# GpSimd sums exponentials of heads 4 to 7, and guesses of reciprocals sit in other places

## The chip, the cores and the metric

The kernel runs on one core of a Trainium2 chip. The metric is the device time of one execution in microseconds (us), lower is better. Engines are called by their names or by their short forms in the profile: TensorE (PE; PEld is its weight load), VectorE (DVE), ScalarE (ACT), GpSimd (POOL), SyncE (SP, which only issues transfers here).

## The reference

Sixteen images of 256 channels by 1024 positions pass two layers in float32. Cut to what matters:

```python
# layer 0: transformer block over the 1024 positions, 8 heads of 32
x_ln = layer_norm(x_flat, g1, beta1)
q, k, v = split(x_ln @ w_qkv.T)
attn = softmax(q @ k.T * 32 ** -0.5)        # per head, 1024 x 1024
y = x_flat + (attn @ v) @ w_proj.T + b_proj
y = y + relu(layer_norm(y, g2, beta2) @ w1.T + b1) @ w2.T + b2
# layer 1: one head of 32 over the same positions, x is y
f, g, h = wf @ x + bf, wg @ x + bg, wh @ x + bh
x0 = h @ softmax(f.T @ g).T
out = (wv @ x0 + bv) * gamma + x
```

## The kernel before, in words

The program is five instruction streams written by hand, one for each engine, with semaphores between them. The loop over images is unrolled (plans START, LOOP for 14 images, LAST, then FINISH for what is left of the last image). Layer 0's attention of an image is 32 steps: steps 0 to 15 are for heads 0 to 3 (g = 0), steps 16 to 31 for heads 4 to 7 (g = 1). A step takes one block of 512 queries (n) and one tile of 128 keys (kt), so within a group n is 0 for eight steps and then 1 for eight steps. In each step:

- TensorE makes four score tiles of 128x512 (`head_scores`, L650, one for each head j) into three PSUM banks in turn. Score j of a step waits until ScalarE has read the bank three scores earlier.
- ScalarE turns each into exponentials in `pr` (`head_exp`, L902). `pr` holds the exponentials of two steps.
- TensorE then runs `step_pv` for the step before: four matmuls exponentials times values (L672, a row each of two passes, so eight instructions in the profile) and four matmuls of `ones` times the same exponentials (L675), which sum them up over the keys: the denominators of the softmax.
- Between these, TensorE makes score tiles of the next image, or of this image's other heads, into a ring of three banks (L614). VectorE takes their row maxima (L1156), which the next attention subtracts. `SPREAD` says how many there are in each step: (0, 0, 4, 5, 5, 6, 5, 5, 4, 3, 4, 4, 3, 4, 3, 3) for steps 16 to 31. The order in a step is score, score, ring, score, ring, score, ring, `step_pv`, ring.

After each eight steps ScalarE copies numerators and denominators out of PSUM (`sums_copy`, L916), and makes a first guess of the reciprocal as exp(-ln(sum)) (`den_recip`, L924 and L926). VectorE improves it by a Newton step and divides in three instructions (`quotient`, parts 0 to 2, L1243, L1246 and L1250, each with two operands in SBUF). ScalarE rounds the quotient (`quot_split`, L933), and VectorE makes the rest (`quotient_lo`, L1255, called "heads" in the table `QUOTIENTS`). The projection of the first query block stands at the end of step 27 and needs the heads of (g, n) = (1, 0).

Layer 1's quotient of the image before is made in steps 0 to 3 of the next: `copy_att` (L887), then four VectorE reciprocals of 64x128 (L1135), two quotients (L1140), then `x0_split_hi` on ScalarE (L893).

GpSimd does parts of the layer norms: those of the next image (`first_norm`) in steps 3 to 14, and for the second norm of this image a sum of the inputs (L476) and a sum of the squares (L482) around steps 28 and 30. SyncE loads the image's x a second time into `xin` for the residual sum (L425), and reads it at the projection (L1192).

## Time and profile before

| what | value |
|---|---|
| median of 3 runs | 4064.27 us (4063.75 to 4064.32) |
| the profiled execution, its own time | 4061.78 us |
| its span (first to last instruction) | 4059.8 us |
| mean granted clock of TensorE, share of full speed | 0.978 |
| PE busy | 3845.4 us |
| DVE busy | 2527.1 us |
| ACT busy | 2098.9 us |
| POOL busy | 429.5 us |

The profiled execution is read as follows: the busy time of an engine is the time in which it had an instruction running. The 2.0 us between its span and its own time lie outside the recorded instructions.

### The profile page before, as it was taken

What the parts mean: (1) busy time and instruction counts of PE and PEld (TensorE: products, weight loads), DVE (VectorE), ACT (ScalarE), POOL (GpSimd) and SP (SyncE); (2) the same over time, 40 slices, a digit from 0 to 9 for tenths busy, and PEclk for the clock granted to TensorE, in tenths of its full rate; (3) what the DMA queues carried; (4) which work ended last, traced back from release to release, by engine and by line L of the source; (5) the groups of instructions that cost most, each with busy time, mean ns of one, the idle gap of its engine ahead of it and who ended that gap; (6) DMA issues with size and microseconds to landing.
All of it is one profiled execution on the core that took longest, in us unless ns stands there. A gap on an engine that the chain in (4) does not pass through costs nothing.

```text
span 4059.8 us, 51297 instructions
## 1 busy us (share of the span) xinstructions
PE 3845.4 (95%) x19892; PEld 2112.4 (52%) x19892; DVE 2527.1 (62%) x3730; ACT 2098.9 (52%) x3377; POOL 429.5 (11%) x330
## 2 busy tenths in 40 slices
PE   3899999999999999999999999999999999999987
PEld 3446464464645546464464645546464464645534
DVE  2765766657666565766657666565766657666534
ACT  1254655546465454655546455454655546455463
POOL 2110202001020110201001020110202001020000
PEclk9799999999999999999999999999999999999998
DMA  2211201112020211101112021211101111021100
GB/s 66 61 32 45 50 22 42 32 45 50 22 53 22 63 32 45 50 22 42 32 45 50 22 51 24 63 32 45 50 22 42 32 45 50 22 51 25 52 1 11
DMA packets 55202, 158.54 MB, mean 39 GB/s; under 512 B 14800, under 2 KB 17584, under 8 KB 54960
## 3 DMA queue, kind: packets, MB, share of 16 engines
q1 hardware_dynamic: 54960, 155.26, 14.5%
q8 instruction: 158, 2.59, 0.3%
q14 instruction: 84, 0.69, 0.1%
HBM read 36.91 MB, written 16.78 MB: 13 GB/s over the span
## 4 chain that ended last, share of the span: by engine, by line
PE 81%; DVE 10%; ACT 4%; issue 2%; POOL 1%; DMA 0%; SPq 0%; ACTq 0%; DVEq 0%
PE lin L561 13%; PE lin L672 12%; PE lin L675 10%; PE lin L650 10%; PE maxp L614 10%; PE lin L694 9%; DVE mx L1156 6%; PE lin L614 4%; PE maxp L561 3%; PE lin L813 3%; PE lin L580 2%; ACT pr L902 2%; PE lin L658 2%; DVE sq L1135 1%; PE maxp L622 1%
## 5 line engine op out<-in xcount | busy, mean ns | idle before, releaser
L902 ACT ACTIVATE pr<-lin 128x512 f32<-128x512 f32 x2048 | 1075.3, 602 | 799.9 <-PE lin L650 797.5
L1156 DVE TENSOR_REDUCE mx<-maxp 128x1 f32<-128x512 f32 x1680 | 1103.3, 684 | 516.8 <-PE maxp L614 513.2
L650 PE MATMUL lin<-qs,ks 97*128 97x512 f32 x2048 | 779.9, 428 | 64.5 <-ACT pr L902 59.2
L614 PE MATMUL maxp<-ks,qs 96*128 96x512 f32 x1680 | 731.4, 456 | 36.9 <-DVE mx L1156 29.9
L1156 DVE TENSOR_REDUCE mx<-lin 128x1 f32<-128x512 f32 x624 | 425.0, 681 | 218.2 <-PE lin L614 215.9
L650 PEld LDWEIGHTS lin<-qs,ks 97*128 97x128 f32 x2048 | 383.8, 190 | 331.4 <-ACT pr L902 212.4
L672 PE MATMUL lin<-pr,vals 128*32 128x512 f32 x4096 | 549.1, 608 | 0.0
L675 PE MATMUL lin<-pr,ones 128*32 128x512 f32 x4096 | 539.5, 599 | 0.0
L614 PEld LDWEIGHTS maxp<-ks,qs 96*128 96x128 f32 x1680 | 322.9, 196 | 411.0 <-DVE mx L1156 313.1
L561 PE MATMUL lin<-act,w_s 128*128 128x512 f32 x1536 | 377.6, 400 | 3.4 <-DVE act L1228 3.4
L561 PEld LDWEIGHTS lin<-act,w_s 128*128 128x128 f32 x1536 | 287.9, 188 | 82.0 <-issue 13.1
L694 PE MATMUL lin<-ks,w_s 128*128 128x512 f32 x1024 | 328.4, 402 | 0.0
L675 PEld LDWEIGHTS lin<-pr,ones 128*32 128x32 f32 x4096 | 133.9, 111 | 309.3 <-issue 309.3
L1261 DVE TENSOR_TENSOR qs<-pr,ks 128x1024 fp32r<-128x1024 f32 x128 | 172.6, 1359 | 167.6 <-ACT ks L995 167.6
L614 PE MATMUL lin<-ks,qs 96*128 96x512 f32 x624 | 269.3, 432 | 0.0
L989 ACT ACTIVATE pr<-lin,bias 128x512 f32<-128x512 f32 x256 | 162.1, 685 | 178.9 <-PE lin L561 178.9
L476 POOL TENSOR_TENSOR sq<-y 128x512 f32<-128x512 f32 x32 | 55.7, 1740 | 1644.8 <-DVE y L1192 1644.8
L694 PEld LDWEIGHTS lin<-ks,w_s 128*128 128x128 f32 x1024 | 191.8, 188 | 51.9 <-issue 7.7
L694 PE MATMUL lin<-qs,w_s 128*128 128x512 f32 x512 | 201.9, 394 | 0.0
L614 PEld LDWEIGHTS lin<-ks,qs 96*128 96x128 f32 x624 | 117.9, 189 | 152.6 <-DVE mx L1156 105.6
L476 POOL TENSOR_TENSOR sq<-xc 128x512 f32<-128x512 f32 x32 | 40.8, 1275 | 1295.9 <-DVE sq L1140 1174.7
L910 ACT ACTIVATE pr<-lin 128x1024 f32<-128x1024 f32 x128 | 129.5, 1025 | 81.8 <-PE lin L658 81.7
(145 smaller groups left out, 3936.6 us busy)
## 6 DMA issues: line engine op xcount, KB each, us to landing
qs<-xc SPq DMA_DIRECT2D x192, 128.0 KB, 2.4
...
```

The lines of the kernel that those rows point to most:

```text
L561: last = pe.matmul(dst, w[:, a, t, cols], src[:, b, t, tok], start=i == 0, stop=i == len(products) - 1)
L614: last = pe.matmul(bank, q[:, t * P:t * P + P], k[:, columns(n)], start=True, stop=True)
L650: pe.matmul(score_banks[unit % 3], ks[0:NEG + 1, h, kt * P:kt * P + P], qs[0:NEG + 1, h, columns(n)], start=True, stop=True).then_inc(scor ...
L672: pe.matmul(att_o[j * DH:j * DH + DH, :], vals[:, kt, (G * g + j) * DH:(G * g + j + 1) * DH], probabilities(unit + j), start=kt == 0, stop ...
L675: last = pe.matmul(att_d[j * DH:j * DH + DH, :], ones[:, :], probabilities(unit + j), start=kt == 0, stop=kt == KT - 1)
L694: last = pe.matmul(pair(name)[:, m, :], w2_s[:, a, k, m * P:m * P + P], b[:, k, :], start=k == 0 and i == 0, stop=k == HT - 1 and i == 2)
L813: pe.matmul(att_o[n * DH:n * DH + DH, :], vals1[:, k, :], pr[:, k % 4, n, :], start=k == 0, stop=k == KT - 1)
L902: nc.scalar.activation(probabilities(unit), score_banks[unit % 3], ACT.Exp, scale=SCALE).then_inc(exp_done, 1)
L910: nc.scalar.activation(pr[:, kt % 4, :, :], lin[:, kt % 2, :, :], ACT.Exp).then_inc(exp_done, 1)
L989: nc.scalar.activation(hid32[:, e, :], pair(f"up{n}_{j}")[:, e, :], ACT.Relu, bias=bias[:, B_FFN + 2 * j + e:B_FFN + 2 * j + e + 1]).then_ ...
L1156: V.tensor_reduce(mx[:, n, item:item + 1], bank, AX.X, ALU.max).then_inc(ring_read, 1)
L1261: V.tensor_tensor(hid_lo[:, 2 * j:2 * j + 2, :], pr[:, j, :, :], hid_hi[:, 2 * j:2 * j + 2, :].bitcast(F32), ALU.subtract).then_inc(hid_sp ...
```

## The change

Five things are edited.

1. In the steps of heads 4 to 7, GpSimd adds up the exponentials of some key tiles in place (`add_exps`): tiles 1, 2, 3 and tiles 4, 5, 6 for n = 0, tiles 1, 2 and tiles 4, 5 for n = 1. TensorE leaves out the denominators' matmuls of these tiles and makes one set of four for each sum, in the step of the tile behind it, after waiting on `exps_added`.
2. `pr` holds three steps instead of two. Which slot a tile takes is written out in `slot`, and a ScalarE exponential waits until the tile before it in its slot has been multiplied and added. `xin` goes; x is loaded into `y`, as soon as `y` has been stacked.
3. The guess of the reciprocal is cut into its logarithm and its exponential, with places of their own, and VectorE's quotients and heads of steps 18 to 20 and 25 to 26 move to 17 and 18, and to 26 and 27. `quot_split` of (1, 0) moves from the middle of step 26 to its end.
4. Layer 1's four reciprocals become a guess by ScalarE (`x0_first_guess`, a logarithm and an exponential of 64x512, behind step 0) and two VectorE instructions of 64x512.
5. The temporary of the last guess of an image lies in `xc` instead of `y`.

```diff
     ITEMS = G * KT
+    SUMMED = [((1, 2, 3), (4, 5, 6)), ((1, 2), (4, 5))]
+    SUMS = G * sum(len(tiles) - 1 for n in range(NCH) for tiles in SUMMED[n])
...
-    PREVIOUS = {1: [("x0 reciprocal", i, 0) for i in range(3)],
-                2: [("x0 reciprocal", 3, 0)] + [("x0", n, 0) for n in range(NCH)], 4: [("x0 lo", 0, 0)]}
+    PREVIOUS = {1: [("x0 reciprocal", i, 0) for i in range(2)],
+                2: [("x0", n, 0) for n in range(NCH)], 4: [("x0 lo", 0, 0)]}
...
                  13: [("quotient", 0, 0, 2)], 15: [("heads", 0, 0)],
-                 18: [("quotient", 0, 1, 0), ("quotient", 0, 1, 1)],
-                 19: [("quotient", 0, 1, 2)], 20: [("heads", 0, 1)],
-                 25: [("quotient", 1, 0, i) for i in range(3)], 26: [("heads", 1, 0)],
+                 17: [("quotient", 0, 1, i) for i in range(3)], 18: [("heads", 0, 1)],
+                 26: [("quotient", 1, 0, i) for i in range(3)], 27: [("heads", 1, 0)],
...
         vals1 = sb("vals1", [P, KT, DH])
-        pr = sb("pr", [P, 4, 2, CH])
+        pr = sb("pr", [P, 6, 2, CH])
...
         def guess(g, n):
-            return {(0, 0): y[:, 0, 0:CH], (1, 1): y[:, 0, CH:2 * CH]}.get((g, n), sq[:, 0, CH:2 * CH])
+            return {(0, 0): y[:, 0, 0:CH], (1, 1): xc[:, 0, CH:2 * CH]}.get((g, n), sq[:, 0, CH:2 * CH])
...
+        def slot(t):
+            return ((0, 1, 2, 0, 2, 0, 1, 0), (1, 0, 2, 1, 2, 1, 0, 1))[t // KT % 2][t % KT]
...
-            return pr[:, unit // 2 % 4, unit % 2, :]
+            return pr[:, 2 * slot(unit // G) + unit % G // 2, unit % 2, :]
+        def sum_of(t):
+            n, kt = (t - STEPS) // KT, t % KT
+            return next(((n, tiles) for tiles in SUMMED[n] if kt in tiles), None) if t >= STEPS else None
+        def sums_before(n, kt, j):
+            added = [(m, k) for m in range(NCH) for tiles in SUMMED[m] for k in tiles[1:]]
+            return added.index((n, kt)) * G + j
...
                     stack0()
+                    for j in range(G):
+                        wait_stacked(sp, it + 1, 0, j)
+                else:
+                    sp.wait_ge(y_free, it * CT * DMA + 1)
+                sp.dma_start(y[:, :, :], x[bass.ds(it, 1), :, :].rearrange("a (t p) n -> p (a t) n", p=P)
+                             ).then_inc(x_loaded, DMA)
+                if pl.more:
...
                         load_next(it + 2)
-                    following = x[bass.ds(it + 1, 1), :, :].rearrange("a (t p) n -> p (a t) n", p=P)
-                    sp.dma_start(xin[:, :, :], following).then_inc(x_loaded, DMA)
...
+            def add_exps(it, n, tiles, kt):
+                first, t = STEPS + n * KT + tiles[0], STEPS + n * KT + kt
+                pool.wait_ge(pv_done, it * PV + first + 1)
+                for j in range(G):
+                    if kt > tiles[1]:
+                        pool.wait_ge(exps_added, it * SUMS + sums_before(n, kt - 1, j) + 1)
+                    pool.wait_ge(exp_done, it * EXPS + t * G + j + 1)
+                    total = probabilities(first * G + j)
+                    nc.gpsimd.tensor_tensor(total, total, probabilities(t * G + j), ALU.add).then_inc(exps_added, 1)
...
                     first_norm(pl, it)
-                for n in range(NCH):
-                    pool.wait_ge(ring_read, uses_up_to(pl, it, ("proj", n, CT - 1)))
-                    add_inputs(1, it, n)
-                    add_squares(1, it, n)
+                for tiles in SUMMED[0]:
+                    for kt in tiles[1:]:
+                        add_exps(it, 0, tiles, kt)
+                add_exps(it, 1, SUMMED[1][0], 2)
+                pool.wait_ge(ring_read, uses_up_to(pl, it, ("proj", 0, CT - 1)))
+                add_inputs(1, it, 0)
+                add_squares(1, it, 0)
+                add_exps(it, 1, SUMMED[1][1], 5)
+                pool.wait_ge(ring_read, uses_up_to(pl, it, ("proj", 1, CT - 1)))
+                add_inputs(1, it, 1)
+                add_squares(1, it, 1)
...
                 for j in range(G):
-                    pe.matmul(att_o[j * DH:j * DH + DH, :], vals[:, kt, (G * g + j) * DH:(G * g + j + 1) * DH],
-                              probabilities(unit + j), start=kt == 0, stop=kt == KT - 1)
-                for j in range(G):
-                    last = pe.matmul(att_d[j * DH:j * DH + DH, :], ones[:, :],
+                    last = pe.matmul(att_o[j * DH:j * DH + DH, :], vals[:, kt, (G * g + j) * DH:(G * g + j + 1) * DH],
                                      probabilities(unit + j), start=kt == 0, stop=kt == KT - 1)
+                def denominators(unit, start, stop=kt == KT - 1):
+                    for j in range(G):
+                        last = pe.matmul(att_d[j * DH:j * DH + DH, :], ones[:, :],
+                                         probabilities(unit + j), start=start, stop=stop)
+                    return last
+                for tiles in SUMMED[n] if g == 1 else ():
+                    if kt == tiles[-1] + 1:
+                        pe.wait_ge(exps_added, it * SUMS + sums_before(n, tiles[-1], G - 1) + 1)
+                        last = denominators(unit - (kt - tiles[0]) * G, False, False)
+                if g == 0 or not sum_of(STEPS + s):
+                    last = denominators(unit, kt == 0)
...
+            def x0_first_guess(it):
+                rows = slice(NCH * DH, 2 * NCH * DH)
+                sc.wait_ge(att_copied, it)
+                nc.scalar.activation(x0_recips[rows], att_copy[rows], ACT.Ln).then_inc(x0_log, 1)
+                sc.wait_ge(x0_log, it)
+                nc.scalar.activation(x0_recips[rows], x0_recips[rows], ACT.Exp, scale=-1.0).then_inc(x0_guess, 1)
...
                 sc.wait_ge(scores_ready, it * EXPS + unit + 1)
-                if unit >= 2 * G:
-                    sc.wait_ge(pv_done, it * PV + unit // G - 1)
-                elif pl.previous:
+                t, j = unit // G, unit % G
+                if t >= 3:
+                    u = max(u for u in range(t) if slot(u) == slot(t))
+                    summed = sum_of(u)
+                    sc.wait_ge(pv_done, it * PV + (u if not summed or u % KT != summed[1][0]
+                                                   else u + summed[1][-1] - summed[1][0] + 1) + 1)
+                    if summed and u % KT != summed[1][0]:
+                        sc.wait_ge(exps_added, it * SUMS + sums_before(summed[0], u % KT, j) + 1)
+                elif t < 2 and pl.previous:
...
-            def den_recip(it, g, n):
+            def den_log_of(pl, it, g, n):
...
                     sc.wait_ge(y_free, it * CT * DMA + 1)
+                elif (g, n) == (1, 1) and pl.more:
+                    for j in range(G):
+                        wait_stacked(sc, it + 1, 0, j)
                 nc.scalar.activation(guess(g, n), den, ACT.Ln).then_inc(den_log, 1)
+            def den_exp(it, g, n):
+                k = it * 4 + 2 * g + n
...
-                for (g, n), copy_at, guess_at, split_at in (((0, 0), KT, (KT + 2, 1), (KT + 6, 1)),
-                                                            ((0, 1), STEPS, (STEPS + 1, 1), (STEPS + 4, 1)),
-                                                            ((1, 0), STEPS + KT, (STEPS + KT, 2), (STEPS + KT + 2, 1))):
-                    if when == (copy_at, 2):
+                for (g, n), copy_at, log_at, exp_at, split_at in (
+                        ((0, 0), (KT, 2), (KT + 2, 1), (KT + 2, 2), (KT + 6, 1)),
+                        ((0, 1), (STEPS, 2), (STEPS + 1, 0), (STEPS + 1, 1), (STEPS + 2, 1)),
+                        ((1, 0), (STEPS + KT, 2), (STEPS + KT + 1, 0), (STEPS + KT + 1, 1), (STEPS + KT + 2, 2))):
+                    if when == copy_at:
                         sums_copy(it, g, n)
-                    if when == guess_at:
-                        den_recip(it, g, n)
+                    elif when == log_at:
+                        den_log_of(pl, it, g, n)
+                    elif when == exp_at:
+                        den_exp(it, g, n)
...
                 uses = [pl.segments[segment][i] for i in split_evenly(len(pl.segments[segment]), parts, part)]
-                if not uses:
+                if not uses or uses[0][0] == "proj":
...
                         other(pl, it, *work)
+                    beside = ()
...
             def x0_reciprocal(it, part):
-                ve.wait_ge(att_copied, it)
-                cols = slice(part * P, (part + 1) * P)
-                V.reciprocal(x0_recips[0:NCH * DH, cols], att_copy[NCH * DH:2 * NCH * DH, cols]).then_inc(x0_recip, 1)
+                sums, log_guess = att_copy[NCH * DH:2 * NCH * DH], x0_recips[NCH * DH:2 * NCH * DH]
+                if part == 0:
+                    ve.wait_ge(x0_guess, it)
+                    V.tensor_tensor(sums, sums, log_guess, ALU.mult).then_inc(x0_recip, 1)
+                else:
+                    ve.wait_ge(x0_recip, it * 2 - 1)
+                    V.scalar_tensor_tensor(out=x0_recips[0:NCH * DH], in0=sums, scalar=-2.0, in1=log_guess, op0=ALU.add,
+                                           op1=ALU.mult).then_inc(x0_recip, 1)
...
             def x0_quotient(it, n):
-                ve.wait_ge(x0_recip, it * 4)
+                ve.wait_ge(x0_recip, it * 2)
                 rows = slice(n * DH, n * DH + DH)
-                V.tensor_tensor(x0[:, n, :], att_copy[rows], x0_recips[rows], ALU.mult).then_inc(x0_ready, 1)
+                V.scalar_tensor_tensor(out=x0[:, n, :], in0=att_copy[rows], scalar=-1.0, in1=x0_recips[rows], op0=ALU.mult,
+                                       op1=ALU.mult).then_inc(x0_ready, 1)
...
                     if n == 0 and m == 0:
-                        if pl.more:
-                            for j in range(G):
-                                wait_stacked(ve, it + 1, 0, j)
-                        ve.wait_ge(y_free, it * CT * DMA + 1)
...
                     V.scalar_tensor_tensor(out=y[:, m, columns(n)], in0=bank,
-                                           scalar=bias[:, B_PROJ + m:B_PROJ + m + 1], in1=xin[:, m, columns(n)],
+                                           scalar=bias[:, B_PROJ + m:B_PROJ + m + 1], in1=y[:, m, columns(n)],
```

`x0_first_guess` is called at the end of step 0 and behind the last image, `add_exps` as shown.

What this does to the order of instructions is seen in three places. TensorE, second image of the program, step 21, from the end of `step_pv` for tile 3 to that for tile 4 (L672 and L711 are values, L675 and L716 denominators, L650 and L689 scores, L614 and L653 the ring). Before, the first row being tile 3's denominators:

```order
L675 MATMUL lin<-pr,ones 32x512 x4
L614 MATMUL lin<-ks,qs 128x512
L614 MATMUL maxp<-ks,qs 128x512
L650 MATMUL lin<-qs,ks 128x512 x2
L614 MATMUL maxp<-ks,qs 128x512
L650 MATMUL lin<-qs,ks 128x512
L614 MATMUL lin<-ks,qs 128x512
L614 MATMUL maxp<-ks,qs 128x512
L650 MATMUL lin<-qs,ks 128x512
L614 MATMUL maxp<-ks,qs 128x512
L672 MATMUL lin<-pr,vals 32x512 x4
L675 MATMUL lin<-pr,ones 32x512 x4
```

Now, the first row being tile 3's values:

```order
L711 MATMUL lin<-pr,vals 32x512 x4
L653 MATMUL lin<-ks,qs 128x512
L653 MATMUL maxp<-ks,qs 128x512
L689 MATMUL lin<-qs,ks 128x512 x2
L653 MATMUL maxp<-ks,qs 128x512
L689 MATMUL lin<-qs,ks 128x512
L653 MATMUL lin<-ks,qs 128x512
L653 MATMUL maxp<-ks,qs 128x512
L689 MATMUL lin<-qs,ks 128x512
L653 MATMUL maxp<-ks,qs 128x512
L711 MATMUL lin<-pr,vals 32x512 x4
L716 MATMUL lin<-pr,ones 32x512 x4
```

The denominators of tile 3 are gone, and those at the end are of the sum of tiles 1 to 3, behind a wait for GpSimd.

GpSimd, same image, from the last scaling of the next image's norm (L499, now L520) on. Before:

```order
L499 TENSOR_TENSOR xc<-xc,sq 128x512 x2
L476 TENSOR_TENSOR sq<-y 128x512
L482 TENSOR_TENSOR sq<-sq 128x512
L476 TENSOR_TENSOR sq<-y 128x512
L482 TENSOR_TENSOR sq<-sq 128x512
L476 TENSOR_TENSOR sq<-xc 128x512
L482 TENSOR_TENSOR sq<-sq 128x512
```

Now (L532 is the new sum, L497 and L503 the sums of inputs and squares):

```order
L520 TENSOR_TENSOR xc<-xc,sq 128x512 x2
L532 TENSOR_TENSOR pr<-pr 128x512 x20
L497 TENSOR_TENSOR sq<-y 128x512
L503 TENSOR_TENSOR sq<-sq 128x512
L532 TENSOR_TENSOR pr<-pr 128x512 x4
L497 TENSOR_TENSOR sq<-y 128x512
L503 TENSOR_TENSOR sq<-sq 128x512
L497 TENSOR_TENSOR sq<-xc 128x512
L503 TENSOR_TENSOR sq<-sq 128x512
```

Twenty sums stand ahead of the first sum of inputs, and four stand behind the first sum of squares.

VectorE, same image, steps 25 to 27 (L1156 and L1240 are the maxima, L1243, L1246 and L1250 are the quotient's parts, now L1323, L1326 and L1330; L1255 and L1335 are the heads). Before:

```order
L1156 TENSOR_REDUCE mx<-maxp 128x1 x2
L1156 TENSOR_REDUCE mx<-lin 128x1
L1156 TENSOR_REDUCE mx<-maxp 128x1
L1243 TENSOR_TENSOR sq<-sq 128x512
L1156 TENSOR_REDUCE mx<-maxp 128x1
L1246 SCALAR_TENSOR_TENSOR sq<-sq 128x512
L1156 TENSOR_REDUCE mx<-lin 128x1
L1250 SCALAR_TENSOR_TENSOR sq<-sq 128x512
L1156 TENSOR_REDUCE mx<-maxp 128x1
L1255 TENSOR_TENSOR act<-sq,act 128x512
L1156 TENSOR_REDUCE mx<-maxp 128x1
L1156 TENSOR_REDUCE mx<-lin 128x1
```

Now:

```order
L1240 TENSOR_REDUCE mx<-maxp 128x1 x2
L1240 TENSOR_REDUCE mx<-lin 128x1
L1240 TENSOR_REDUCE mx<-maxp 128x1
L1323 TENSOR_TENSOR sq<-sq 128x512
L1240 TENSOR_REDUCE mx<-maxp 128x1
L1326 SCALAR_TENSOR_TENSOR sq<-sq 128x512
L1240 TENSOR_REDUCE mx<-lin 128x1
L1330 SCALAR_TENSOR_TENSOR sq<-sq 128x512
L1240 TENSOR_REDUCE mx<-maxp 128x1 x2
L1335 TENSOR_TENSOR act<-sq,act 128x512
L1240 TENSOR_REDUCE mx<-lin 128x1
```

The three parts of the quotient stand one step later, each behind a maximum of step 26, and the heads behind the first maximum of step 27, the step at whose end the projection stands.

## Rows read from the trace of the kernel before

**Rows 1.** The page: busy time of each engine, and the chain's shares by engine.
```profile
PE 3845.4 (95%) x19892; PEld 2112.4 (52%) x19892; DVE 2527.1 (62%) x3730; ACT 2098.9 (52%) x3377; POOL 429.5 (11%) x330
...
PE 81%; DVE 10%; ACT 4%; issue 2%; POOL 1%; DMA 0%; SPq 0%; ACTq 0%; DVEq 0%
```

**Rows 2.** TensorE in order of time, steps 18 to 25: start, duration, line, [idle before].
```profile
1223.15 0.50 PE L614 MATMUL lin<-ks,qs 96*128 96x512 f32 x1
...
1234.17 1.06 PE L672 MATMUL lin<-pr,vals 128*32 128x512 f32 x8
1235.05 1.04 PE L675 MATMUL lin<-pr,ones 128*32 128x512 f32 x8
1236.02 0.50 PE L614 MATMUL lin<-ks,qs 96*128 96x512 f32 x1
...
1246.73 1.06 PE L672 MATMUL lin<-pr,vals 128*32 128x512 f32 x8
...
1248.58 0.50 PE L614 MATMUL lin<-ks,qs 96*128 96x512 f32 x1
```

**Rows 3.** Groups by form: busy, mean ns of one, idle before.
```profile
L675 PE MATMUL lin<-pr,ones 128*32 128x512 f32 x4096 | 539.5, 599 | 0.0
...
L1135 DVE RECIPROCAL sq<-sq 64x128 f32<-64x128 f32 x64 | 59.8, 938 | 20.3 <-ACT sq L887 19.9
...
L476 POOL TENSOR_TENSOR sq<-y 128x512 f32<-128x512 f32 x32 | 55.7, 1740 | 1644.8 <-DVE y L1192 1644.8
...
L490 POOL TENSOR_TENSOR sq<-sq 128x512 f32<-128x512 f32 x32 | 41.2, 1286 | 183.4 <-ACT sq L856 183.4
```

**Rows 4.** VectorE in order of time, a pair of maxima in step 22.
```profile
1241.96 1.28 DVE L1156 TENSOR_REDUCE mx<-maxp 128x1 f32<-128x512 f32 x2
```

**Rows 5.** GpSimd in order of time, the second sum of inputs.
```profile
1300.69 2.19 POOL L476 TENSOR_TENSOR sq<-y 128x512 f32<-128x512 f32 x1 [24.55 <-DVE y L1192]
```

**Rows 6.** VectorE in order of time, at the same moment.
```profile
1300.53 3.44 DVE L1261 TENSOR_TENSOR qs<-pr,ks 128x1024 fp32r<-128x1024 f32 x2
```

**Rows 7.** TensorE in order of time, steps 17, 25 and 27.
```profile
1217.15 0.51 PE L650 MATMUL lin<-qs,ks 97*128 97x512 f32 x1 [0.74 <-ACT pr L902]
...
1251.60 0.50 PE L650 MATMUL lin<-qs,ks 97*128 97x512 f32 x1 [1.59 <-ACT pr L902]
...
1259.63 0.50 PE L614 MATMUL maxp<-ks,qs 96*128 96x512 f32 x1
...
1261.36 0.40 PE L650 MATMUL lin<-qs,ks 97*128 97x512 f32 x1
```

**Rows 8.** ScalarE in order of time, steps 24 to 26.
```profile
1249.77 0.63 ACT L924 ACTIVATE sq<-sq 128x512 f32<-128x512 f32 x1
...
1257.13 0.62 ACT L933 CAST act<-sq 128x512 fp32r<-128x512 f32 x1
```

**Rows 9.** One stretch of step 25: busy of each engine, then PEclk, DMA share, GB/s.
```profile
1253.30:1256.60 3.30, 3.30 (x15) 1.41 (x5) 1.21 (x3) 0.44 (x1) 0.00 (x0) 0.50 0.00 0
```

**Rows 10.** TensorE in order of time, steps 29 to 31 and the end of the attention.
```profile
1275.18 0.50 PE L614 MATMUL lin<-ks,qs 96*128 96x512 f32 x1
...
1276.93 1.02 PE L626 MATMUL lin<-sq,avg 128*128 128x512 f32 x2
...
1285.97 3.11 PE L580 MATMUL lin<-wqkv_s,nrm 128*128 128x256 f32 x24
```

**Rows 11.** ScalarE in order of time, the squares of the second norm.
```profile
1273.71 1.08 ACT L848 ACTIVATE sq<-xc 128x1024 f32<-128x1024 f32 x1
```

**Rows 12.** TensorE in order of time, step 3 of the image, waiting for the ring.
```profile
1147.92 0.50 PE L614 MATMUL maxp<-ks,qs 96*128 96x512 f32 x1 [0.81 <-DVE mx L1156]
```

**Rows 13.** ScalarE in order of time, steps 0 and 1.
```profile
1136.89 3.08 ACT L902 ACTIVATE pr<-lin 128x512 f32<-128x512 f32 x6
```

**Rows 14.** TensorE in order of time, the last image, two steps without a ring.
```profile
3903.93 1.06 PE L672 MATMUL lin<-pr,vals 128*32 128x512 f32 x8
...
3907.39 1.07 PE L672 MATMUL lin<-pr,vals 128*32 128x512 f32 x8
```

13 lines of the change are left out of this document (9 added, 4 removed).

## The prediction

> **What bounds the kernel now.** The page comes first: TensorE is busy in 95% of the span and holds 81% of the chain that ended last, VectorE 10%, and GpSimd works for 11% [rows 1]. So a microsecond of matmuls that is taken out should come back, as long as nobody else is late behind it. Next come TensorE's instructions in order of time in one image. In steps 19 to 23 nothing stands idle between them: values at 1234.17, denominators at 1235.05, the next ring tile at 1236.02. So a set of denominators takes 0.97 us (1236.02 - 1235.05) and a set of values 0.88 us (1235.05 - 1234.17) [rows 2]. The places where TensorE does wait in the attention are few: in step 17 for 0.74 us and in step 25 for 1.59 us on an exponential that stands behind ScalarE's copy and guess [rows 7], and in step 3 for 0.81 us on VectorE's maxima, late behind the reciprocals of layer 1 [rows 12]. The change works on all three, and puts GpSimd on the path.
>
> **The matmuls that go, and the waits for n = 0.** Heads 4 to 7 lose ten sets of denominators an image (tiles 1 to 6, and 9, 10, 12, 13, if n = 1's are counted from 8 on) and gain four for the sums: six times 0.97 = 5.8 us an image, 3.9 of it in n = 0 and 1.9 in n = 1. GpSimd pays with 24 adds of 128x512. Nearest row: an add or product of two SBUF tiles of the same size takes 1.286 us [rows 3]; I take 1.28 for each, since adds that do not depend on one another can follow at once.
>
> For tiles 1 to 3 the eight adds start when the values of tile 1 are done, which is 1223.15 less the denominators, and end 8 x 1.28 = 10.2 us later, 10.35 with the handing over (an allowance of mine). TensorE's way to the same point: from 1223.15 to the values of tile 4 at 1234.17 are 11.02 us, less two sets of denominators (1.94), plus the values themselves (0.88): 9.96 us [rows 2]. It waits 0.4 us. For tiles 4 to 6 the way goes from 1236.02 to 1246.73, 10.71 - 1.94 + 0.88 = 9.65 us [rows 2]: a wait of 0.7 us. The exponentials that wait for an add (tiles 5 and 8, the last one until the eighth add is done) are read by TensorE later than that, so they add nothing. n = 0 brings 3.9 - 1.1 = **2.8 us**.
>
> VectorE does not take over as the bound there: two maxima take 1.28 us together, 0.60 to 0.64 each [rows 4], so five cost 3.0 to 3.2 us, against a step of 3.2 us (4.2 less 0.97).
>
> **Steps 16, 17, 24 and 25.** The logarithm now stands ahead of both exponentials, the guess's exponential behind two. In step 25 one call of 0.63 us leaves the wait of 1.59 [rows 7, 8]; in step 17 one call of 0.63 comes ahead of the exponential that TensorE already waits 0.74 for [rows 7]. The two cancel: **0**.
>
> **Steps 26 and 27.** VectorE now has four maxima and three quotient parts in step 26. The first maximum of that step can be read some 1.8 us before the values of tile 9 are done (two scores and a ring tile into the step, of 3 us). Six instructions at 0.60 end 1.8 us after that point, and there GpSimd has begun the adds of tiles 9 and 10. Do the two hold each other up? Near 1300.6 two VectorE instructions with two operands in SBUF took 3.44 us together, and GpSimd's add beside them 2.19 instead of 1.28 [rows 5, 6]. So I add 0.7, half an add: the quotient is ready at 2.5. `quot_split`, now behind the exponentials of step 26, takes 0.62 [rows 8], the first exponential of step 27 another 0.60, and the fourth score of step 27 can start at 3.8. Before, it came 1.73 us after the same point (1261.36 - 1259.63) [rows 7]. Cost: **-2.1 us**. The heads are ready about when TensorE comes to the projection, so they add nothing.
>
> The Trainium skill, "SBUF — State Buffer", section "Who interferes with whom", says that a VectorE instruction with two SBUF inputs and a GpSimd instruction that reads SBUF exclude one another for a whole instruction, and that reductions never do. By this rule the maxima of steps 19 to 24 leave the adds alone and only the quotient and the norm's scaling meet them; the rows at 1300.6 agree (2.19 and 3.44 us). Without any such wait the sum would be some 1.2 us an image better, that is 19 us.
>
> **Steps 29 to 31.** From 1275.18 to 1285.97 TensorE took 10.8 us, three sets of denominators in it [rows 10]; it has three now too (the sum's, tile 14's and tile 15's). But GpSimd: ScalarE's squares end at 1274.79 [rows 11], formerly 0.4 us before the denominators of tile 12 ended. With these gone they end 0.6 us behind the values; GpSimd's sum of squares follows until 1.95, the variance's matmul wanted it at 1.75 (1276.93 - 1275.18): 0.3 late [rows 10]. Only then come the four adds of tile 13, until 1.95 + 5.1 = 7.1, and 7.7 with one turn for VectorE's scaling of the norm. TensorE has the values of tile 14 at 7.3, waits until 7.85, then makes two sets of denominators (9.8), a ring tile, and values and denominators of tile 15: 12.0. That is 1.2 more than before, so n = 1 brings 1.9 - 1.2 = **0.7 us**.
>
> **Layer 1's quotient.** VectorE loses 4 x 0.94 us [rows 3] and gains two instructions of about 0.69: 2.4 us less. What TensorE gets of it lies between the 0.81 us it is seen waiting [rows 12] and 2.4; I take 1.6. ScalarE gains two calls of 0.63 between exponentials that ran without a gap (six in 3.08 us [rows 13]) and for which TensorE waits: -1.26. Together **+0.35**.
>
> **Loads.** x goes into y at about step 20, behind the stacking transfers, and is needed in step 27, over 25 us later; a load of 1 MB less is needed elsewhere. 0. If it were late, the first projection would wait, and all the ring behind it.
>
> **The sum.** 2.8 + 0 - 2.1 + 0.7 + 0.35 = 1.75 us for each of 14 images: 24.6. The first has no layer 1 behind it: 1.4. The last has no ring, and its step takes 3.46 us (3907.39 - 3903.93) [rows 14], 2.5 without denominators: three steps are 7.5 us against 10.35 of adds, so it waits 2 x 2.9 for a saving of 3.9: -2. Behind the last image the reciprocals save 1.1. Together 25 us. The profiled execution, with its span of 4059.8, took 4061.8, so 4037 for one like it; the median of the runs lies 2.5 us higher: **4039 us**.
>
> TensorE's clock is left out of the sum. Behind the wait of 1.59 us in step 25 the granted clock of 3.3 us was 0.50, the lower level of 1.2 GHz [rows 9]; half of such a stretch, about 1.7 us, is lost each time. The shorter wait in step 25 should bring fewer of these, the new ones in steps 1, 17 and 27 (1.3 to 2 us) as many again. One more per image would be 27 us.
>
> **Rivals.**
> - *Small gain*, as summed: 4020 to 4055. Chance 0.40.
> - *Larger gain*: the waits of steps 27 and 31 hide behind work that I see as waiting, and the clock is not lowered more. 2.1 + 1.2 us more, 16 times, is 53 more: 3986, or 3960 to 4020. For it speaks that TensorE's busy 95% leaves little else to wait for; against it, that `quot_split` blocks ScalarE's queue with all exponentials of step 27 behind it. Chance 0.26.
> - *No difference*: the gain is eaten by VectorE, whose five maxima at 0.64 just fill a step, or by one lowered clock per image: 4056 to 4072. Chance 0.15.
> - *Slower, by the adds*: if an add between two exponential tiles takes longer than 1.28, TensorE waits at three places for 8 + 8 + 4 = 20 of them. Each 0.1 us costs 2.0 us an image, so the gain is gone at 1.37 us an add, and at the 1.74 that the sum with y takes on average [rows 3] the kernel takes 7.4 x 16 = 118 us more, 4182. For it: that row. Against it: that sum runs beside VectorE's work on two SBUF tiles, and the adds of n = 0 run beside maxima. Chance 0.19.
>
> Range 3990 to 4080: it leaves out part of the larger gain and the far end of slower adds. About 0.2% (8 us) is what a measurement of this kernel can tell from no change; faster 0.66, the same 0.15, slower 0.19.
>
> **What would show it.** In the new profile the adds should read 1.26 to 1.30 us; TensorE should wait 0.4 to 0.7 us on GpSimd ahead of the sums' denominators in steps 21 and 24; the fourth score of step 27 should wait some 2 us on an exponential behind L1003; the exponentials of step 31 should wait on GpSimd; step 3 should have no wait on a maximum, step 1 one of 1.3 us on an exponential. Adds over 1.37 us, or a mean granted clock well under 0.978, would make the forecast wrong to the slow side; no wait in step 27, to the fast side.

## The result and the profile after

| | before | after |
|---|---|---|
| median, same chip | 4066.98 us (4058.91 to 4073.77, 19 runs) | 4059.82 us (4051.1 to 4066.45, 19 runs) |
| the profiled execution, own time | 4061.78 us | 4059.82 us |
| its span | 4059.8 us | 4057.6 us |
| mean granted clock | 0.978 | 0.970 |

The ratio is 0.9983, with an interval of 0.9977 to 0.999: the change gains some 7 us, where 28 were forecast. The page of the kernel after, its busy times and its chain's shares by engine (before: [rows 1]):

```profile
PE 3803.3 (94%) x19124; PEld 2094.6 (52%) x19124; DVE 2531.6 (62%) x3698; ACT 2120.0 (52%) x3409; POOL 926.3 (23%) x714
...
PE 77%; DVE 9%; ACT 6%; issue 4%; POOL 4%; DMA 0%; SPq 0%; ACTq 0%; POOLq 0%; DVEq 0%
```

TensorE works 42 us less (3845.4 before), and the span is only 2.2 us shorter. GpSimd's busy time has doubled. Its share of the chain rose only from 1% to 4%: the adds are not a new bound. Groups by form of the kernel after (busy, mean ns of one | idle before): the denominators [rows 3] are 3328 instead of 4096 instructions, and the adds are new.

```profile
L716 PE MATMUL lin<-pr,ones 128*32 128x512 f32 x3328 | 432.4, 602 | 6.0 <-POOL pr L532 6.0
...
L532 POOL TENSOR_TENSOR pr<-pr 128x512 f32<-128x512 f32 x384 | 497.5, 1330 | 747.1 <-PE lin L711 724.7 <-PE lin L716 22.4
```

In all, TensorE waited 6.0 us for GpSimd's sums, and 3.0 of it in two waits of 1.48 us in the last image. TensorE in order of time, steps 22 to 27 of the same image as [rows 2] and [rows 7]:

```profile
1242.24 1.06 PE L711 MATMUL lin<-pr,vals 128*32 128x512 f32 x8
...
1245.57 1.06 PE L711 MATMUL lin<-pr,vals 128*32 128x512 f32 x8
1246.85 1.92 PE L716 MATMUL lin<-pr,ones 128*32 128x512 f32 x16 [0.21 <-POOL pr L532]
...
1251.05 0.50 PE L689 MATMUL lin<-qs,ks 97*128 97x512 f32 x1 [0.93 <-ACT pr L965]
...
1255.65 1.07 PE L711 MATMUL lin<-pr,vals 128*32 128x512 f32 x8
1256.65 0.50 PE L653 MATMUL maxp<-ks,qs 96*128 96x512 f32 x1
...
1259.66 0.49 PE L653 MATMUL maxp<-ks,qs 96*128 96x512 f32 x1 [1.20 <-DVE mx L1240]
1260.20 0.50 PE L689 MATMUL lin<-qs,ks 97*128 97x512 f32 x1
...
1260.98 1.93 PE L711 MATMUL lin<-pr,vals 128*32 128x512 f32 x8
1262.84 2.21 PE L600 MATMUL lin<-act,wproj_s 128*128 128x512 f32 x6
```

A step without denominators takes 3.33 us (1245.57 - 1242.24). The wait of step 25 fell from 1.59 to 0.93 us. In step 27 there is the new wait, and behind it the values of tile 10 take 1.93 us instead of 1.06. Why they do stands in the busy times by stretch of the same kernel (PE, PEld, DVE, ACT, POOL, then the granted clock, DMA share, GB/s):

```profile
1255.00:1258.00 3.00, 3.00 (x18) 1.36 (x16) 3.00 (x6) 1.41 (x3) 1.17 (x1) 1.00 0.02 5
1258.00:1261.00 3.00, 1.75 (x8) 0.65 (x8) 3.00 (x4) 1.97 (x5) 3.00 (x3) 0.94 0.00 0
1261.00:1264.00 3.00, 3.00 (x12) 1.15 (x12) 2.71 (x4) 0.61 (x2) 2.04 (x2) 0.50 0.00 0
```

TensorE was busy for 1.75 of 3.00 us; then its clock stood at 0.50, the level of 1.2 GHz, for the next stretch. So it is in 14 of the 16 images. The time from the values of tile 10 to those of tile 11 is 7.14 us (median over the 14 images of the loop). In the first image the clock stayed whole here, and it is 6.34 us: the lowered stretch costs 0.8 us there (0.9 on average). The same point in that image, TensorE and then VectorE:

```profile
286.03 1.07 PE L711 MATMUL lin<-pr,vals 128*32 128x512 f32 x8
287.74 1.66 PE L600 MATMUL maxp<-act,wproj_s 128*128 128x512 f32 x6 [0.64 <-DVE mx L1240]
```

```profile
285.29 1.80 DVE L1335 TENSOR_TENSOR act<-sq,act 128x512 fp32r<-128x512 f32 x1
287.01 0.68 DVE L1240 TENSOR_REDUCE mx<-maxp 128x1 f32<-128x512 f32 x1
```

At the full clock TensorE waits 0.64 us ahead of the projection, for the maximum that stands behind the heads, and the heads take 1.80 us beside GpSimd's adds. Where the clock is lowered, the slower matmuls cover this wait. `e2_add_late` below, with a whole clock and heads of 0.68 us, takes 5.64 us: 0.70 less than 6.34.

One figure bounds the two effects. The span times the mean granted clock is about what the span would be at the full clock; the rest, span times one less the clock, bounds what the lowered clock takes (a bound: behind step 27 a lowered stretch cost 0.8 us and not the 1.7 that the prediction took for half of one).

| profiled execution | span x clock | lost to the clock, at most |
|---|---|---|
| before | 3970 us | 89 us |
| after | 3936 us | 122 us |
| difference | 34 us gained | 33 us lost |

Over all runs the medians of span times clock are 3964 before and 3932 after: at most 32 us gained and 25 given back, at clocks of 0.975 and 0.970.

The steps give it more closely. If of every step only the images count in which the clock was whole, the steps of an image of the loop add up to 242.5 us before and 240.9 after. (After, no image of the loop has it whole from step 31 to the next image's first values, nor behind step 27; an estimate takes these from `e1_quot25`, 100.6 us, and from the first image, 6.34 us.) Over all 14 images of the loop the means are 243.6 and 243.2 us. So the edits gain 1.6 us an image, 23 us in 14, and the lowered clock takes back 1.3 us an image more than it did before, 18 us. Of these 1.3 us, 0.5 is the difference between the stretches behind step 27 (1.1) and those behind step 25 that went (0.6). Another 0.5 is lost between the values of tile 0 and tile 1 of the image, where the clock is lowered in 5 of 16 images (5.4 to 6.3 us for 3.93), and 0.2 behind the first values of heads 4 to 7.

### The profile page after: what moved, and what is told of

Its sections match the earlier page's. It is cut to its first block, busy times and chain, and to the rows that moved or that the text cites. A ratio compares the mean times of both kernels' runs of the same rounds, so it can differ in the third digit from the quotient of the medians.

```text
span 4057.6 us, 50304 instructions
## 1 busy us (share of the span) xinstructions
PE 3803.3 (94%) x19124; PEld 2094.6 (52%) x19124; DVE 2531.6 (62%) x3698; ACT 2120.0 (52%) x3409; POOL 926.3 (23%) x714
## 4 chain that ended last, share of the span: by engine, by line
PE 77%; DVE 9%; ACT 6%; issue 4%; POOL 4%; DMA 0%; SPq 0%; ACTq 0%; POOLq 0%; DVEq 0%
PE lin L600 13%; PE lin L711 11%; PE lin L743 9%; PE maxp L653 9%; PE lin L716 9%; PE lin L689 8%; DVE mx L1240 6%; PE maxp L600 4%; PE lin L653 3%; PE lin L862 3%; ACT pr L965 3%; PE lin L619 2%; POOL pr L532 2%; PE lin L697 2%; PE maxp L661 1%
## 5 line engine op out<-in xcount | busy, mean ns | idle before, releaser
L1240 DVE TENSOR_REDUCE mx<-maxp 128x1 f32<-128x512 f32 x1680 | 1102.0, 685 | 497.7 <-PE maxp L653 494.6
L689 PE MATMUL lin<-qs,ks 97*128 97x512 f32 x2048 | 782.7, 429 | 87.7 <-ACT pr L965 81.6
L653 PE MATMUL maxp<-ks,qs 96*128 96x512 f32 x1680 | 727.3, 455 | 42.7 <-DVE mx L1240 38.2
L532 POOL TENSOR_TENSOR pr<-pr 128x512 f32<-128x512 f32 x384 | 497.5, 1330 | 747.1 <-PE lin L711 724.7
L689 PEld LDWEIGHTS lin<-qs,ks 97*128 97x128 f32 x2048 | 383.2, 190 | 361.9 <-ACT pr L965 239.4
L711 PE MATMUL lin<-pr,vals 128*32 128x512 f32 x4096 | 564.5, 624 | 0.0
L653 PEld LDWEIGHTS maxp<-ks,qs 96*128 96x128 f32 x1680 | 323.1, 196 | 410.7 <-DVE mx L1240 286.3
L1240 DVE TENSOR_REDUCE mx<-lin 128x1 f32<-128x512 f32 x624 | 426.8, 684 | 114.6 <-PE lin L653 114.3
L716 PE MATMUL lin<-pr,ones 128*32 128x512 f32 x3328 | 432.4, 602 | 6.0 <-POOL pr L532 6.0
L497 POOL TENSOR_TENSOR sq<-xc 128x512 f32<-128x512 f32 x32 | 41.0, 1280 | 1303.5 <-DVE sq L1223 1181.6
L653 PE MATMUL lin<-ks,qs 96*128 96x512 f32 x624 | 271.4, 435 | 1.2 <-DVE mx L1240 1.2
L716 PEld LDWEIGHTS lin<-pr,ones 128*32 128x32 f32 x3328 | 107.7, 111 | 266.7 <-issue 230.4
L653 PEld LDWEIGHTS lin<-ks,qs 96*128 96x128 f32 x624 | 117.5, 188 | 157.3 <-DVE mx L1240 89.7
L503 POOL TENSOR_TENSOR sq<-sq 128x512 f32<-128x512 f32 x64 | 82.4, 1287 | 418.6 <-ACT sq L897 418.6
```

The lines of the kernel that those rows point to most:

```text
L532: nc.gpsimd.tensor_tensor(total, total, probabilities(t * G + j), ALU.add).then_inc(exps_added, 1)
L653: last = pe.matmul(bank, q[:, t * P:t * P + P], k[:, columns(n)], start=True, stop=True)
L689: pe.matmul(score_banks[unit % 3], ks[0:NEG + 1, h, kt * P:kt * P + P], qs[0:NEG + 1, h, columns(n)], start=True, stop=True).then_inc(scor ...
L711: last = pe.matmul(att_o[j * DH:j * DH + DH, :], vals[:, kt, (G * g + j) * DH:(G * g + j + 1) * DH], probabilities(unit + j), start=kt == ...
L716: last = pe.matmul(att_d[j * DH:j * DH + DH, :], ones[:, :], probabilities(unit + j), start=start, stop=stop)
L1240: V.tensor_reduce(mx[:, n, item:item + 1], bank, AX.X, ALU.max).then_inc(ring_read, 1)
```

## The experiments

Each was compared with the kernel before on its own chip (before: medians of 4065.8 to 4068.4 us there). The clocks and products are medians over the runs.

| version | median | ratio to before, interval | clock | span x clock |
|---|---|---|---|---|
| after | 4059.8 us | 0.9983, 0.9977 to 0.999 | 0.970 | 3932 |
| e1_quot25 | 4018.8 us | 0.9876, 0.9857 to 0.9896 | 0.977 | 3924 |
| e5_fill27 | 4072.8 us | 1.002, 1.0006 to 1.0034 | 0.966 | 3931 |
| e3_no_sums | 4078.9 us | 1.0037, 1.0024 to 1.0049 | 0.975 | 3981 |
| e4_x0_old | 4060.8 us | 0.9992, 0.9979 to 1.0005 | 0.972 | 3944 |
| e2_add_late | 4043.5 us | 0.9936, 0.9923 to 0.995 | 0.971 | 3923 |
| e7_quot25_log17 | 4002.0 us | 0.9829, 0.9815 to 0.9843 | 0.976 | 3905 |
| e8_pad3 | 4057.1 us | 0.9977, 0.9963 to 0.9991 | 0.974 | 3947 |
| e9_pad8 | 4096.9 us | 1.0068, 1.0055 to 1.008 | 0.965 | 3950 |
| e10_x0_late | 3988.0 us | 0.9809, 0.9796 to 0.9823 | 0.977 | 3897 |
| e6_fill25_before | 4063.6 us | 0.9993, 0.9983 to 1.0003 | 0.974 | 3956 |

**The quotient back in step 25.** The kernel after, with the quotient and `quot_split` of (1, 0) at their old places:

```diff
-                 26: [("quotient", 1, 0, i) for i in range(3)], 27: [("heads", 1, 0)],
+                 25: [("quotient", 1, 0, i) for i in range(3)], 26: [("heads", 1, 0)],
...
-                        ((1, 0), (STEPS + KT, 2), (STEPS + KT + 1, 0), (STEPS + KT + 1, 1), (STEPS + KT + 2, 2))):
+                        ((1, 0), (STEPS + KT, 2), (STEPS + KT + 1, 0), (STEPS + KT + 1, 1), (STEPS + KT + 2, 1))):
```

> The changed kernel with one thing undone: the quotient of heads 4 to 7, n = 0, stands in steps 25 and 26 again and its rounding by ScalarE in the middle of step 26. Theory A (the wait of step 27 costs twice: 2.0 us by itself, and 1.6 us because TensorE's granted clock falls to its lower level behind it in every image): no wait of over 0.3 us in step 27, no lowered stretch behind it, and 14 or 15 x 3.6 = 50 us less than the changed kernel's 4060, so about 4010. Theory B (the 1.6 us behind the wait are the late heads, held up by GpSimd, and the clock is incidental): the heads are early here too, so the same gain; the two are told apart by the kernel with repeated scores. Theory C (the wait only moves to another place, step 25 or 26): 4050 to 4060.

It took 4018.8 us, 41 less than after. From the values of tile 9 to those of tile 10 it takes 4.01 us instead of 5.28, which is 1.27 less, or 20 us in 16 images, with the work the same. From there to the values of tile 11 it takes 5.62 for 7.14: of the 1.5 us, 0.7 is the wait ahead of the projection, which goes with the heads done early, and 0.8 the clock, together some 22 us. The forecast of 4010 counted all of it as clock. TensorE in order of time, then the busy times by stretch, at the projection of the same image:

```profile
1242.76 1.06 PE L711 MATMUL lin<-pr,vals 128*32 128x512 f32 x8
1243.76 1.66 PE L600 MATMUL lin<-act,wproj_s 128*128 128x512 f32 x6
```

```profile
1240.00:1243.00 3.00, 2.90 (x13) 1.36 (x16) 3.00 (x6) 2.22 (x5) 3.00 (x3) 1.00 0.00 0
1243.00:1246.00 3.00, 3.00 (x18) 1.84 (x11) 1.53 (x3) 0.09 (x1) 1.94 (x2) 1.00 0.00 0
```

The stretch ahead of the projection is busy for 2.90 of 3.00 us, and the clock stays at 1.00. The six matmuls take 1.66 instead of 2.21 us. The profiled execution, with a clock of 0.983, is the fastest of the five (3997.3 us), so its trace shows fewer lowered stretches than the median run would.

**The wait of step 27 filled with work.** The kernel after, with one score tile of step 27 made five times over (the same product each time):

```diff
-                pe.matmul(score_banks[unit % 3], ...
-                          start=True, stop=True).then_inc(scores_ready, 1)
+                for _ in range(5 if g * STEPS + s == 27 and j == 2 else 1):
+                    last = pe.matmul(score_banks[unit % 3], ...
+                last.then_inc(scores_ready, 1)
```

> The changed kernel, but the third score tile of step 27 is made five times in a row into the same bank before it is handed over (four more matmuls of 0.23 us, the same result), so that TensorE is at work for most of the time it otherwise waits there. No wait of another engine is removed. Theory A: the granted clock stays at its upper level behind step 27 in most images, the step from the values of tile 10 to those of tile 11 takes 5.6 us instead of 7.1, and the kernel takes 15 x 1.6 = 24 us less: about 4036. Theory B: nothing gained, 4060, or up to 15 x 0.9 = 14 us more if the repeats come late.

The lowered clock behind step 27 did go, but the kernel became 13 us slower than after, where 24 faster was one forecast and up to 14 slower the other. From the values of tile 10 to those of tile 11 it takes 6.37 us and not the 5.6 expected, as the projection waits 0.66 us for the maximum behind the late heads here too. Busy times by stretch of this version: behind step 27, then around the first values of the image and at the end of layer 1.

```profile
1257.00:1260.00 3.00, 3.00 (x14) 2.42 (x13) 1.79 (x3) 0.27 (x1) 0.00 (x0) 1.00 0.00 0
```

```profile
1131.50:1134.80 3.30, 1.93 (x6) 0.78 (x5) 2.80 (x5) 3.22 (x7) 0.00 (x0) 1.00 0.00 0
1135.10:1138.40 3.30, 3.30 (x17) 0.60 (x16) 1.28 (x2) 0.82 (x2) 0.00 (x0) 0.50 0.00 0
1346.70:1356.80 10.10, 9.93 (x23) 6.55 (x23) 8.45 (x14) 0.06 (x1) 0.00 (x0) 0.50 0.00 0
```

In other places the clock fell more than in the kernel after: between the values of tile 0 and tile 1, in 10 of 16 images for 5, behind a wait of 1.21 us on ScalarE that the kernel after has too; behind the first values of heads 4 to 7, in 8 images for 2; and for 10 us on end in a layer 1 that nobody had edited, in 3 images for none. The span times the clock stays the same, 3931 against 3932. So to take one lowered stretch away by force is not to win it.

**No sums on GpSimd.** `SUMMED` is empty, so that TensorE makes all denominators; all else is as after.

```diff
-    SUMMED = [((1, 2, 3), (4, 5, 6)), ((1, 2), (4, 5))]
+    SUMMED = [(), ()]
...
-                add_exps(it, 1, SUMMED[1][0], 2)
...
-                add_exps(it, 1, SUMMED[1][1], 5)
```

> The changed kernel without GpSimd's sums: all denominators are made by matmuls as before, everything else as changed. By the terms: 5.8 us of matmuls an image come back (93 us); of the waits, those on GpSimd (0.2 to 0.7 us each) go. Against the kernel before it has the later quotient (1.3 us an image without GpSimd in its way), the logarithm in step 17 (0.6), that in step 25 (-0.6), layer 1's guess (+0.2): 1.5 x 15 = 22 us more than before if the clock falls as often as before, 4090. If the clock falls behind step 27 in every image here too (wait alone), 4100. If the wait of step 27 needs GpSimd's hold-up to lower the clock, 4080.

At 4078.9 us it is 19 slower than after, and in span times clock 49. From the values of tile 0 to those of tile 8 it takes 33.98 us, where after takes 31.19. That is 2.79 for n = 0, and 2.8 was forecast, but the parts were not right. A step from which the denominators are gone is 0.85 us shorter (3.32 for 4.17) and not 0.97: values with no denominators behind them take 1.00 us to the next instruction (1256.65 - 1255.65 above) instead of 0.88. Shorter waits on GpSimd make up for it. From the values of tile 9 to those of tile 10 it takes 4.70 us, 0.43 more than before: so much the late quotient costs without any adds beside it. In step 27 TensorE has no wait and the clock behind it stays whole, and from tile 10 to tile 11 it takes 6.49 us, as before, so the projection does not wait either. VectorE in order of time, the quotient's end and the heads, without sums:

```profile
1262.75 0.68 DVE L1328 SCALAR_TENSOR_TENSOR sq<-sq 128x512 f32<-128x512 f32 x1
...
1264.55 0.68 DVE L1333 TENSOR_TENSOR act<-sq,act 128x512 fp32r<-128x512 f32 x1
```

And in the kernel after, with GpSimd's four adds behind it:

```profile
1257.82 1.18 DVE L1330 SCALAR_TENSOR_TENSOR sq<-sq 128x512 f32<-128x512 f32 x1
1258.92 1.28 DVE L1240 TENSOR_REDUCE mx<-maxp 128x1 f32<-128x512 f32 x2
1260.12 1.79 DVE L1335 TENSOR_TENSOR act<-sq,act 128x512 fp32r<-128x512 f32 x1
```

```profile
1236.79 10.00 POOL L532 TENSOR_TENSOR pr<-pr 128x512 f32<-128x512 f32 x8 [1.42 <-PE lin L716]
1256.83 6.21 POOL L532 TENSOR_TENSOR pr<-pr 128x512 f32<-128x512 f32 x4 [10.04 <-PE lin L711]
```

The instructions with two operands in SBUF take 0.50 and 1.11 us longer, four adds 6.21 instead of 5.0; a pair of maxima takes its 1.28 as ever.

**The adds of tiles 9 and 10 later.** The kernel after, where GpSimd first waits until VectorE has made the heads of (1, 0):

```diff
+                pool.wait_ge(heads_ready, it * 4 + 3)
                 add_exps(it, 1, SUMMED[1][0], 2)
```

> The changed kernel, but GpSimd begins the adds of tiles 9 and 10 only when the heads of (1, 0) are done (a wait on VectorE more, about 4 us later; the sum is needed some 8 us after that). The prediction priced the hold-up of quotient and adds at 0.7 us of the 2.1. The step tables say more: with no sums at all the step from the values of tile 9 to those of 10 took 4.70 us, with them 5.28 + 0.97 = 6.25, so 1.5 us is the hold-up. Then this kernel has 3.8 us in that step instead of 5.3, and 15 x 1.5 = 22 us less at a like clock; with the lowered stretch behind step 27 gone as well, up to 45 us less: 4015 to 4037. If the hold-up is only 0.7, 10 us less at a like clock.

It took 4043.5 us. TensorE in order of time, step 27, and the busy times by stretch:

```profile
1250.82 0.49 PE L654 MATMUL maxp<-ks,qs 96*128 96x512 f32 x1 [0.70 <-DVE mx L1241]
```

```profile
1249.00:1252.00 3.00, 2.25 (x8) 0.95 (x6) 3.00 (x6) 1.80 (x4) 0.00 (x0) 1.00 0.00 0
1252.20:1255.20 3.00, 3.00 (x17) 1.80 (x10) 1.96 (x4) 0.58 (x2) 3.00 (x3) 1.00 0.00 0
```

The wait fell from 1.20 to 0.70, the step by 0.57 us (4.71 for 5.28), the clock behind it is whole, and the projection no longer waits (5.64 us to the values of tile 11). But between the values of tile 0 and tile 1 the clock is now lowered in 14 of 16 images (5.56 us for 3.93), so that the mean clock hardly rises, and the time stays above the 4015 to 4037 that were expected. The wait of 0.70 that is left is VectorE's own: six of its instructions and a maximum in a row. Without sums TensorE reached this point 0.97 later and had nothing to wait for. So the loss in this step splits in three: 0.43 as without sums, 0.98 in which the matmuls left out became waiting, 0.57 by GpSimd. The 0.70 at the projection is GpSimd's as well: 1.27 us in all.

**Layer 1's reciprocals by VectorE again.** All of edit 4 undone.

```diff
-    PREVIOUS = {1: [("x0 reciprocal", i, 0) for i in range(2)],
-                2: [("x0", n, 0) for n in range(NCH)], 4: [("x0 lo", 0, 0)]}
+    PREVIOUS = {1: [("x0 reciprocal", i, 0) for i in range(3)],
+                2: [("x0 reciprocal", 3, 0)] + [("x0", n, 0) for n in range(NCH)], 4: [("x0 lo", 0, 0)]}
...
-                    elif when == (0, 2):
-                        x0_first_guess(it)
```

> The changed kernel with layer 1's quotient by VectorE's four reciprocals again and without ScalarE's guess. The prediction had this part at +0.35 us an image gained: then this kernel takes 5 us more than the changed one, 4065. The trace of the changed kernel reads the other way: 1.7 us lost ahead of the first values of an image, 1.5 gained behind the second, so 0.2 us lost: 4057. Theory of noise: no difference that can be measured.

At 4060.8 us it cannot be told from after by time. By steps, edit 4 costs 1.28 us up to step 0 (101.14 against 99.86 from the last step of an image to the first of the next) and gains 1.53 us from the values of tile 1 to those of tile 2 (4.27 against 5.80): 0.25 an image. Both figures of the first pair hold lowered stretches; where the clock was whole it is 100.6 (`e1_quot25`) against 99.16 (two images of this version), so the gain is 0.1. The span times clock is 12 us more without the edit, which these steps do not explain.

**The logarithm of (0, 1) back behind two exponentials.** As `e1_quot25`, and:

```diff
-                        ((0, 1), (STEPS, 2), (STEPS + 1, 0), (STEPS + 1, 1), (STEPS + 2, 1)),
+                        ((0, 1), (STEPS, 2), (STEPS + 1, 1), (STEPS + 1, 1), (STEPS + 2, 1)),
...
-                    elif when == exp_at:
+                    if when == exp_at:
```

> The kernel with the quotient back in steps 25 and 26 (4019 before), and the logarithm of (0, 1) back behind two exponentials in step 17. The prediction's term for this move is +-0.63 us; by it this kernel takes 15 x 0.63 = 9 us less, 4010, at a like clock. If the granted clock's lowered stretches are decided by small shifts of the whole image, it may be off that by 20 us either way.

4002.0 us, 17 less than `e1_quot25`, where 9 were expected, give or take 20 by the clock. From the last values of heads 0 to 3 to the first of heads 4 to 7 it takes 3.99 us for 4.63, the 0.64 that edit 3 had cost there; 16 times are 10 us. What the other 7 are is not shown.

**Work added ahead of the values.** The kernel after, with 3 and with 8 extra matmuls for each image (shown with 3; `e9_pad8` has `range(8)`):

```diff
+                    for _ in range(3):
+                        pe.matmul(pair("vals0")[:, 0, :], w1_s[:, HI, 0, 0:P], nrm[:, HI, 0, 0:CH], start=True, stop=True)
```

> The changed kernel with three more matmuls of 128x512 an image ahead of the values of the next image, written where those come next; nothing waits for them. Work added: 3 x 0.22 x 15 = 10 us. If the time followed the work, 4070. Theory A2 (whether a wait of TensorE is followed by a lowered stretch of clock is decided by where it lies, so that the same waits give another number of stretches when the image is shifted): span times mean granted clock goes up by 10 us, the time itself by anything from -20 to +40.

> The same with eight more matmuls an image: 8 x 0.22 x 15 = 26 us of work. If the time followed the work, 4086. Theory A2: span times mean granted clock up by 26 us, the time by 0 to 60, and its place among the lowered stretches different from that of the kernel with three.

Eight cost 1.64 us an image in their place, so three 0.6, or 10 us in all. The three made the kernel no slower (4057.1 us, single runs from 4051.4 to 4082.3 at clocks of 0.975 to 0.965); the eight made it 37 us slower, 26 of it by their work. The span times the clock rose by 15 and 18 us, where 10 and 26 had been expected.

**The guess for layer 1 one step later.** As `e7_quot25_log17`, and:

```diff
-    PREVIOUS = {1: [("x0 reciprocal", i, 0) for i in range(2)],
-                2: [("x0", n, 0) for n in range(NCH)], 4: [("x0 lo", 0, 0)]}
+    PREVIOUS = {2: [("x0 reciprocal", i, 0) for i in range(2)] + [("x0", n, 0) for n in range(NCH)], 4: [("x0 lo", 0, 0)]}
...
-                    elif when == (0, 2):
+                    elif when == (1, 2):
```

> The changed kernel with the quotient of (1, 0) back in step 25, quot_split back in the middle of step 26 and the logarithm of (0, 1) back behind two exponentials of step 17 (that version had a median of 4002 us), and with ScalarE's logarithm and exponential for layer 1's sums moved from the end of step 0 to the end of step 1, VectorE's two parts from step 1 to step 2. Theory A: the 1.28 us that the two calls cost in step 0 is a matter of that place, where the exponentials are behind; one step later they have caught up. Then the stretch from step 31 to step 0 of the next image falls by 1.28 us in 15 images, 19 us, and the time is 3983. Theory B: TensorE waits for the two calls in any place, because ScalarE has no slack in the first steps of heads 0 to 3: the 1.28 us moves to steps 1 and 2 and the time stays at 4002. Theory C: VectorE's two parts are late in step 2 and hold up the maxima of step 3, which costs 0.8 us in step 3: 4002 - 19 + 12 = 3995.

The time, 3988.0 us, is near theory A's 3983, but the trace does not show its mechanism: the cost moved to step 3 instead, as in theory C, and was 1.33 us for 0.8. The stretch up to the first values of an image does fall by 1.29 us, and that from the values of tile 1 to tile 2 rises by 1.33: TensorE in order of time, where VectorE is now late with four parts among the maxima.

```profile
1126.07 0.51 PE L652 MATMUL maxp<-ks,qs 96*128 96x512 f32 x1 [0.34 <-DVE mx L1239]
...
1127.38 0.50 PE L652 MATMUL lin<-ks,qs 96*128 96x512 f32 x1 [0.57 <-DVE mx L1239]
```

What the version gains comes from elsewhere: in `e7_quot25_log17` the clock was lowered between the values of tile 0 and tile 1 in 8 of 16 images (5.3 to 6.4 us), here in none (3.94). Over 16 images that is 15 us, and the versions differ by 14. A time that fits is no proof of the reason. It is the fastest version, 1.9% below before.

**The wait of step 25 filled, in the kernel before.** The third score tile of step 25 is made five times over, with the edit of `e5_fill27` (25 for 27).

> The kernel before, with the third score tile of step 25 made five times by TensorE (the same result four times more), so that the wait of 1.59 us there is spent working. Theory A: the wait is what lowers the clock in steps 24 and 25 of half the images; with it filled those stretches go, 8 times 1.7 us, and no others come: the time is 4067 - 14 = 4053 and the granted clock rises from 0.975 to 0.979. Theory B: the lowered stretches belong to the kernel as a whole and come back at other places, as they did when the wait of step 27 was filled in the changed kernel: the time stays within 6 us of 4067 and the clock stays at 0.975 or falls, while the span times the clock stays at 3964.

Theory B holds in the main: 4063.6 us, a ratio with 1 in its interval, and a clock of 0.974 (the span times clock is 10 us less, where theory B had it unchanged). The lowered stretches behind the wait of step 25 went (from the values of tile 8 to those of tile 9 of heads 4 to 7, 3.93 us in every image of the loop; before, 4.51 on average and 3.95 at the full clock). Others came: from the values of tile 2 to tile 3 of the image it takes 6.3 to 6.7 us for 5.02 in 8 of 16 images, and in 5 images layer 1 ran lowered for 10 us on end.

## Why the prediction was wrong

The forecast was 4039, the kernel takes 4060. The sum for a whole clock was about right, in part because its errors cancel; the step that failed is the one that left the clock out.

- **Denominators of n = 0**: 2.8 forecast, 2.79 measured. Eight adds take 10.00 us, the forecast 10.2; the wait on GpSimd is 0.2 to 0.3 us instead of 0.4 and 0.7. A set of denominators was worth 0.85 us and not 0.97, so that the sum fits by luck in part.
- **Steps 17 and 25**: forecast 0. The logarithm costs 0.64 in step 17, and brings 0.66 in step 25 (the wait of 1.59 became 0.93).
- **Steps 26 and 27**: mis-sized. 2.1 lost by forecast; up to the values of tile 10 it is 1.98 (5.28 + 0.97 - 4.27, with a set at the forecast's price). But "The heads are ready about when TensorE comes to the projection, so they add nothing" failed: the heads took 1.79 us, and at the full clock the projection waits for the maximum behind them, 0.70 us more, so 2.7 in all. The fourth score starts 3.55 us after the ring tile (1260.20 - 1256.65), forecast 3.8. The profile names VectorE's maximum as what TensorE waits for, 1.20 us; that maximum stands behind the quotient's last part, which GpSimd held up. ScalarE, named in the forecast, is ready at the same time.
- **Steps 29 to 31**: mis-sized. Forecast 12.0 us, 1.2 more than before; measured 11.34, 0.55 more. The sum of squares ends as forecast, but the four adds take 4.98 us, ending before TensorE has finished tile 14's values, so it doesn't wait. n = 1 brings 1.4 for 0.7, which makes up for the projection's wait.
- **Layer 1**: 0.35 forecast, 0.25 measured (1.53 - 1.28), 0.1 at the full clock.
- **The last image**: 2 lost by forecast; it takes 128.95 us from its first values to its last, before 126.98. Its two waits on GpSimd are of 1.48 us, not 2.9. So this fits by luck as well: the rest is longer waits on exponentials, 1.2 us ahead of the projection, and a second lowered stretch (4.29 us from the values of tile 14 to those of tile 15; 2.60 in `e1_quot25`).
- **The sum**: 25 forecast at an unchanged clock. By the steps at the full clock it is 1.6 us an image for 1.75, 23 us in the 14 images of the loop; span times clock gives 34 and 32 as upper bounds.
- **The clock**, the failing step: "The shorter wait in step 25 should bring fewer of these, the new ones in steps 1, 17 and 27 ... as many again". They were not as many, but more. In the profile before 7 of 16 images had a lowered stretch behind the wait of step 25; after, 14 of 16 have one behind step 27, and 5 of 16 one behind the first values of the image, where before none had (4.2 us at most). The lowered clock cost 1.1 us an image before and 2.4 after: 18 us over the loop, of a gain of 23. The mean clock fell by 0.005 in the runs (0.008 in the profiles); each 0.001 is at most 4 us, so 20 to 32 us at most. The text named "one more per image would be 27 us", and made it only a part of the rival of no difference with 0.15. That rival's other half, VectorE's five maxima, did not come: steps of five take 3.32 us.

The rule of "SBUF — State Buffer" in the Trainium skill, section "Who interferes with whom", that a VectorE instruction with two SBUF inputs contends with a GpSimd instruction that reads SBUF and a reduction does not, is borne out by the rows of L1330, L1335 and L532 above (1.18 and 1.79 instead of 0.68 us; 6.21 instead of 5.0), and by the maxima beside them, which keep their 1.28 a pair.

What stays open is what decides where the lowered stretches fall. The wait of 1.20 us in step 27 brought one in 14 of 16 images of the kernel after, but the same wait, with the same work around it, in 6 of 16 of `e4_x0_old`, where only layer 1's quotient differs. A wait of 1.59 us before brought one in 7 of 16 images; 0.93 us in step 25 brought none in the loop of the kernel after; the 1.21 us ahead of the first values of an image brought one in 5 of 16 images of the kernel after and in 14 of `e2_add_late`; and filling a wait moved the stretches to places that no edit had touched. The runs show that the clock is worth most of the whole change here (18 of 23 us), and that its next place is not foretold by the wait alone.
